# The edge stage of a GNN layer: five stretches of edges side by side on the five ring slots, and another first step

## The chip, the cores and the metric

One core of a Trainium2 chip runs one program, written by hand for each engine: TensorE (PE), VectorE (DVE), ScalarE (ACT), GpSimd (POOL) and SyncE (SP), which only issues DMAs. The metric is the device time of one execution in microseconds. The engines meet through semaphores: `wait_ge(s, n)` holds an engine until the count is n, `then_inc` raises it when an instruction is done (by 16 for a DMA that has landed).

## What is computed

A layer over 1250 nodes of 512 features and 20000 edges, then a mixture of experts over the same rows. What matters here is the start:

```
dst = min(int(1250 * uniform(20000) ** 2), 9999), sorted;  src reordered with it
xn  = layernorm(x)
msg = relu(xn[src] + edge_attr)              # 20000 x 512, f32
agg = segment_sum(msg, dst, 1250)
h   = xn + agg
h   = relu(h @ W1 + b1) @ W2 + b2;  h = xn + h;  batch norm over the nodes
x   = x + h
x   = x + moe(layernorm(x))                  # router, 8 experts, the best 2 per row
```

Because dst is sorted, consecutive edges go to the same or neighbouring nodes; because it is drawn as a square, small node numbers get many edges and large ones few.

## The kernel before, in words

The nodes are ten tiles of 128. The edges are cut into 40 steps (NSTEP) of 512 (STEP), the last of 32 edges. A step has four columns (J) of 128 edges, one edge per partition and column. A step's edge features lie in slot r of the ring `ea`, and its gathered rows of xn in slot r of the ring `xg`; each ring has five slots (RING). Eight rounds (ROUNDS) of five steps make the 40. Step g is handled at position g, on slot g mod 5.

Each step passes these engines:

- **SP** loads 1 MB of edge features (`load_edges`, L265 to L269). Loads 0 and 1 go out at once, loads 2, 3 and 4 after the rows of xn have been written to DRAM (`s_xnd`, L274), and every later one when TensorE has signalled that the step five positions earlier is done (`s_step`, L279 and L283). Behind the last edge load stand the loads of W1 and W2 (L290).
- **GpSimd** gathers the rows xn[src] by four indirect DMAs, one per column (`gathers`, L355 to L359). It waits for `s_xgp`: that ScalarE has copied the step that held the slot.
- **ScalarE** copies the gathered rows to PSUM in two halves (`to_psum`, L455 to L462), each once the addition of the step before has released that half (`s_sum`), and later applies the relu in place in `ea` (`relu`, L464 to L466). Its order is copy(0), then for every g: copy(g+1), relu(g) (L468 to L478).
- **VectorE** adds the two in place in `ea` (`add`, L704 to L711), and in `segment` (L727 to L739), for each node tile that the step's edges touch, makes four one-hot matrices (L734) and adds the product of before from PSUM into the aggregate `agg` (`accumulate`, L725). Its order is add(0), add(1), then for every g: segment(g), add(g+2) (L742 to L748; L756 to L762 for the last round).
- **TensorE** multiplies, in `segment` (L1115 to L1129), for each of these node tiles the four one-hot matrices with the four columns of messages (L1125) and adds up in one of two PSUM banks. After the step a small matmul (L1129) raises `s_step`, behind all reads of the slot.

The number of node tiles of a step is not known when the program is built. The smallest and the largest dst of each step are turned into tile numbers on the chip (`span_v`), and `segment(g)` loops from the first tile to the last. So a step inside one tile has one product, and one that holds a boundary between two tiles has two.

Behind the last step, VectorE adds the last product into agg (L763, L725), and TensorE turns agg (L1071) and starts the first layer (L1077 to L1081), which needs W1 split into a rounded part (ScalarE, L482, behind the last relu) and a rest (`split_low(0)`, L753). In VectorE's order `split_low(0)` stands ahead of segment(39). Everything after this, two layers, batch norm, router and the experts, depends on the finished aggregate.

Of the kernel before, what the change touches and what calls it, by code (L numbers as in the profile page):

```python
# [13 lines left out]
P = 128  # L14
# [5 lines left out]
def gnn_moe_program(nc, x, src, dst, edge_attr, W1, b1, W2, b2, gamma, beta,  # L20
# [14 lines left out]
    J = 4  # L35
# [4 lines left out]
    RING = 5  # L40
# [38 lines left out]
    with ExitStack() as ctx:  # L79
# [165 lines left out]
        def within(n):  # L245
            return n if isinstance(n, int) else nc.s_assert_within(
                n, 0, CHUNK, skip_runtime_bounds_check_because="at most CHUNK chunks")

        def normed(engine, g, b):

            engine.wait_ge(s_xna, g + 1)
            engine.wait_ge(s_xnv, b - (g + 1))


        @block.sync
        def _(sp):
            for g, (a, b) in enumerate(GROUPS):
                if b < NT:
                    sp.dma_start(x_sb[:, a:b, :], xrows(x, a, b)).then_inc(s_xin[g], 16)
                else:  # L260
                    sp.wait_ge(s_padx, 1)
                    sp.dma_start(x_sb[0:LASTN, NT - 1, :], x[(NT - 1) * P:N, :]).then_inc(s_xin[g], 16)
            sp.wait_ge(s_ids, 64)

            def load_edges(g, r):  # L265
                sp.dma_start(ea[:, r, :, :],
                             edge_attr[bass.ds(g * STEP, STEP), :].rearrange("(p j) d -> p j d", j=J)
                             ).then_inc(s_ea[r], 16)

            AHEAD = 2  # L270
            for r in range(RING):
                if r == AHEAD:
                    sp.wait_ge(s_xnd, 16 * len(GROUPS))
                load_edges(r, r)  # L274
            with sp.Fori(1, ROUNDS - 1) as i:
                for r in range(RING):
                    g = i * RING + r
                    sp.wait_ge(s_step, g - RING + 1)
                    load_edges(g, r)  # L279
            for r in range(RING):  # L280
                g = NSTEP - RING + r
                sp.wait_ge(s_step, g - RING + 1)
                if g < NFULL:  # L283
                    load_edges(g, r)
                else:
                    sp.dma_start(ea[0:TAILP, r, 0, :], edge_attr[g * STEP:E, :]).then_inc(s_ea[r], 16)


            for i, w in enumerate((W1, W2)):
                sp.dma_start(raw[:, i, :].rearrange("p (k d) -> p k d", k=KD), w.rearrange("(k p) d -> p k d", p=P)  # L290
                             ).then_inc(s_w12[i], 16)


            def load_gu(e, q):
                for half, w in enumerate((w_gate, w_up)):
                    sp.dma_start(raw[:, q % SRING, :].rearrange("p (k t c) -> p k t c", k=KD, t=2)[:, :, half, :],
                                 w[e, :, q * MPP * P:(q + 1) * MPP * P].rearrange("(k p) c -> p k c", p=P)
                                 ).then_inc(s_raw[q % SRING], 16)

            def load_dn(e, c):  # L300
                r = (GUC + c) % SRING
                kk = KH // DC
                for half in (0, 1):
                    k0 = c * kk + half * kk // 2
                    sp.dma_start(raw[:, r, half * H:(half + 1) * H].rearrange("p (k d) -> p k d", d=D),
                                 w_down[e, k0 * P:(k0 + kk // 2) * P, :].rearrange("(k p) d -> p k d", p=P)
                                 ).then_inc(s_raw[r], 16)

            sp.wait_ge(s_w12l, 2)
            load_gu(0, 1)  # L310
            sp.wait_ge(s_ul, NC * KD)
            load_gu(0, 2)
            sp.wait_ge(s_l1, NC * KD)
            load_gu(0, 0)
            sp.wait_ge(s_x1, NT)
            sp.dma_start(xrows(out, 0, NT - 1), x_sb[:, 0:NT - 1, :]).then_inc(s_sum0, 16)
            sp.dma_start(out[(NT - 1) * P:N, :], x_sb[0:LASTN, NT - 1, :]).then_inc(s_sum0, 16)

            def rest(e):

                sp.wait_ge(s_wl, e * PARTW + 1)
                load_gu(e, 3)
                for c in range(DC):
                    sp.wait_ge(s_wl, e * PARTW + (c + 2))
                    load_dn(e, c)

            rest(0)
            with sp.Fori(1, NX) as e:
                for q in range(SRING):
                    sp.wait_ge(s_wl, e * PARTW - SRING + (q + 1))  # L330
                    load_gu(e, q)
                rest(e)

            sp.wait_ge(s_all, 1)
# [3 lines left out]
        def _(pool):  # L338
# [13 lines left out]

            def gathers(g, parts=P, width=J):  # L355
                for j in range(width):
                    pool.indirect_dma_start(xg[0:parts, g % RING, j, :], None, xn_dram[:, :],  # L357
                                            bass.IndirectOffsetOnAxis(ap=srcT[0:parts, g, j:j + 1], axis=0)
                                            ).then_inc(s_xg[g % RING], 16)  # L359

            pool.wait_ge(s_idx, 1)
            pool.wait_ge(s_xnd, 16 * len(GROUPS))
            for g in range(NSTEP):
                if g >= RING:
                    pool.wait_ge(s_xgp, (g - RING + 1) * HALVES)
                if g < NFULL:
                    gathers(g)
                else:
                    gathers(g, TAILP, 1)


            pool.wait_ge(s_sloti, 1)
# [51 lines left out]
        def _(act):  # L424
# [42 lines left out]

            act.wait_ge(s_turned, 1)  # L468
            to_psum(0, 0, 1)
            with act.Fori(0, ROUNDS - 1) as i:  # L470
                for r in range(RING):
                    to_psum((r + 1) % RING, i * RING + (r + 1), i + 1 + (r + 1) // RING)
                    relu(r, i * RING + (r + 1))
            for r in range(RING):
                g = NSTEP - RING + r
                if g + 1 < NSTEP:
                    to_psum((r + 1) % RING, g + 1, ROUNDS, J if g + 1 < NFULL else 1)
                relu(r, g + 1, J if g < NFULL else 1)  # L478
# [135 lines left out]
        def _(dve):  # L614
# [124 lines left out]
                    dve.reg_add(unit, unit, 1)  # L739

            dve.wait_ge(s_agg0, len(GROUPS))
            add(0, 0, 1)  # L742
            add(1, 1, 1)
            dve.wait_ge(s_spanv, 1)
            with dve.Fori(0, ROUNDS - 1) as i:
                for r in range(RING):
                    segment(i * RING + r)
                    add((r + 2) % RING, i * RING + (r + 2), i + 1 + (r + 2) // RING)  # L748
            def split_low(i):

                w, h = ((W1_l, W1_h), (W2_l, W2_h))[i]
                dve.wait_ge(s_w12h, i + 1)
                dve.tensor_tensor(w[:, :, :], raw[:, i, :].rearrange("p (k d) -> p k d", k=KD),  # L753
                                  h[:, :, :].bitcast(F32), ALU.subtract).then_inc(s_w12l, 1)

            for r in range(RING):  # L756
                g = NSTEP - RING + r
                if g == NFULL:
                    split_low(0)
                segment(g, J if g < NFULL else 1)  # L760
                if r + 2 < RING:
                    add(r + 2, g + 2, ROUNDS, J if g + 2 < NFULL else 1)  # L762
            accumulate(dve.snap(unit, min_val=1, max_val=NSTEP * NT + 1))  # L763
            products = dve.snap(unit, min_val=1, max_val=NSTEP * NT + 1)
            dve.wait_ge(s_acc, products + 1)
# [302 lines left out]
        def _(pe):  # L1068
# [46 lines left out]
            def segment(g, r, count, width=J):  # L1115
                lo, hi = (pe.value_load(span_v[0:1, k, bass.ds(g, 1)], min_val=0, max_val=NT - 1) for k in (0, 1))
                with pe.Fori(lo, hi + 1) as k:
                    u = pe.snap(unit, min_val=1, max_val=NSTEP * NT)
                    pe.wait_ge(s_msg, count)
                    pe.wait_ge(s_acc, u)  # L1120
                    acc = ps[:, bass.ds(u % 2, 1), :].rearrange("p a d -> p (a d)")
                    parts = P if width == J else TAILP
                    for j in range(width):
                        pe.wait_ge(s_hot, u * J - (J - 1) + j)
                        pe.matmul(acc, onehot[0:parts, j, :], ea[0:parts, r, j, :], start=(j == 0),  # L1125
                                  stop=(j == width - 1)).then_inc(s_seg, J // width)
                    pe.reg_add(unit, unit, 1)

                pe.matmul(ps[:, 2, 0:1], ident[:, :], ident[:, 0:1], start=True, stop=True).then_inc(s_step, 1)  # L1129

            pe.wait_ge(s_spanv, 1)
            with pe.Fori(0, ROUNDS - 1) as i:
                for r in range(RING):
                    segment(i * RING + r, r, i * RING + (r + 1))
            for r in range(RING):
                g = NSTEP - RING + r
                segment(g, r, g + 1, J if g < NFULL else 1)

            def turn_aggregate(a, b):
                for c in range(a, b):  # L1140
# [207 lines left out]
```

## Time and profile before

| what | value |
|---|---|
| median of 3 runs | 777.65 us (775.86 to 778.77) |
| the profiled execution, its own time | 776.03 us |
| its span, first to last instruction | 774.0 us |
| granted TensorE clock, mean over the span | 0.958 of full speed |
| busy TensorE, VectorE, ScalarE, GpSimd | 89%, 61%, 46%, 33% of the span |
| DMA | 161.8 MB, 209 GB/s on average |

The page divides the span into 40 slices of 19.35 us. The edge stage lies in slices 1 to 12, about 25 to 253 us. Times in the trace count from the start of the span. A matmul in f32 of the stage is recorded as two instructions, each with its own load of weights. In rows of instructions the line is that of kernel.py, and "idle before" with an arrow names what ended the engine's idle time. "issue" there means that nothing in the profile explains the wait.

### The profile page before, as it was taken

To read this page: it belongs to the slowest core of one execution; us is meant where nothing else is said; L and a number is where in the kernel's file an instruction comes from. 1 tells how busy PE (TensorE), PEld (TensorE's weight loads), DVE (VectorE), ACT (ScalarE), POOL (GpSimd) and SP (SyncE) were. 2 spreads that over 40 slices of the span, in tenths; PEclk is the share of its full clock that TensorE was granted. 3 is DMA by queue.
4 is the path that set the end of the run, shared out by engine and by line. 5 is a ranking of instruction groups with operands and counts; after the bars stand their busy time and mean duration, and the time that the engine had idled before them with its cause. 6 is when DMAs were issued, how large, how long until landed. Compare 5 with 4: busy or idle time off the path is not lost.

```text
span 774.0 us, 11882 instructions
## 1 busy us (share of the span) xinstructions
PE 692.0 (89%) x3331; PEld 538.6 (70%) x3332; DVE 468.6 (61%) x801; ACT 358.5 (46%) x406; POOL 252.9 (33%) x242
## 2 busy tenths in 40 slices
PE   0565899899999899994999999999999999999994
PEld 0432444344444788782897998989989899898993
DVE  7485969778887444768765654536555365554420
ACT  2485867778675341461362543425424254242410
POOL 1577777777730000000402504115042150421301
PEclk9979989999999899985999999999999999999998
DMA  8989999999992013063656734637346373462100
GB/s 293 354 261 403 400 402 405 402 401 404 403 389 103 1 55 107 4 224 109 220 186 215 242 110 168 210 135 243 108 159 219 135 246 109 149 227 81 43 1 34
DMA packets 72592, 161.80 MB, mean 209 GB/s; under 512 B 6361, under 2 KB 39145, under 8 KB 67576
## 3 DMA queue, kind: packets, MB, share of 16 engines
q1 hardware_dynamic: 51808, 98.52, 35.9%
q0 software_dynamic: 17888, 57.63, 20.3%
q10 hardware_dynamic: 2872, 5.37, 2.0%
q8 instruction: 11, 0.18, 0.1%
q14 instruction: 13, 0.11, 0.0%
HBM read 148.63 MB, written 13.51 MB: 209 GB/s over the span
## 4 chain that ended last, share of the span: by engine, by line
PE 68%; POOL 9%; DVE 8%; issue 6%; DMA 4%; ACT 2%; DVEq 2%; ACTq 0%; POOLq 0%
PE ps L1077 18%; PE ps L1081 17%; PE ps L1079 17%; PE ps L1125 11%; POOL xg L357 9%; PE ps L1071 3%; DMA xg<-xn_rows,srcT 2%; DVE stats L642 1%; PE ps L1220 1%; DVEq L729 1%; DVE onehot L734 1%; DVE gu_l L864 1%; DMA x_sb<-in_x_dram 1%; DVE dn_l L864 1%; DMA xn_rows<-xn 1%
## 5 line engine op out<-in xcount | busy, mean ns | idle before, releaser
L1125 PE MATMUL ps<-ea,onehot 128*128 128x512 f32 (+1 forms) x386 | 185.0, 629 | 32.5 <-DVE onehot L734 32.1
L357 POOL DMA_INDIRECT xg<-xn_rows,srcT x157 | 149.9, 955 | 69.6 <-issue 46.6
L1077 PE MATMUL ps<-rT_h,gu_h 128*128 128x352 f32 x512 | 165.3, 323 | 0.5 <-DVE rT_l L949 0.5
L1081 PE MATMUL ps<-rT_h,gu_l 128*128 128x352 f32 x512 | 165.6, 323 | 0.0
L1079 PE MATMUL ps<-rT_l,gu_h 128*128 128x352 f32 x512 | 164.8, 322 | 0.0
L1125 PEld LDWEIGHTS ps<-ea,onehot 128*128 128x128 f32 (+1 forms) x386 | 73.5, 199 | 113.6 <-issue 102.3
L398 POOL DMA_INDIRECT out_dram<-y_sb,target x24 | 25.7, 1072 | 284.2 <-DVE y_sb L966 281.2
L710 DVE TENSOR_TENSOR ea<-ea,ps 128x1024 f32<-128x1024 f32 (+1 forms) x79 | 92.2, 1208 | 25.4 <-ACT ps L461 25.4
L461 ACT COPY ps<-xg 128x1024 f32<-128x1024 f32 (+1 forms) x79 | 77.7, 1005 | 60.7 <-DMA xg<-xn_rows,srcT 31.7
L1077 PEld LDWEIGHTS ps<-rT_h,gu_h 128*128 128x128 f32 x512 | 96.2, 188 | 1.5 <-DVE rT_l L949 1.0
L1081 PEld LDWEIGHTS ps<-rT_h,gu_l 128*128 128x128 f32 x512 | 97.1, 190 | 0.0
L1079 PEld LDWEIGHTS ps<-rT_l,gu_h 128*128 128x128 f32 x512 | 96.4, 188 | 0.3
L864 DVE TENSOR_TENSOR gu_l<-raw,gu_h 128x2048 fp32r<-128x2048 f32 x32 | 73.7, 2302 | 35.4 <-ACT gu_h L508 31.4
L382 POOL DMA_INDIRECT rows<-x_rows,slot_i x24 | 37.6, 1565 | 150.3 <-DVE slot_i L940 142.3
L563 ACT CAST hT_h<-act_m 128x352 fp32r<-128x352 f32 x64 | 31.1, 487 | 116.3 <-DVE act_m L955 116.3
L466 ACT ACTIVATE ea<-ea 128x2048 f32<-128x2048 f32 (+1 forms) x40 | 75.0, 1874 | 4.3 <-DVE ea L710 4.3
L1077 PE MATMUL ps<-dn_h,hT_h 128*128 128x512 f32 (+1 forms) x192 | 76.8, 400 | 0.0
L1081 PE MATMUL ps<-dn_h,hT_l 128*128 128x512 f32 (+1 forms) x192 | 75.9, 395 | 0.0
L1079 PE MATMUL ps<-dn_l,hT_h 128*128 128x512 f32 (+1 forms) x192 | 75.5, 393 | 0.0
L508 ACT CAST gu_h<-raw 128x2048 fp32r<-128x2048 f32 x32 | 60.9, 1909 | 17.4 <-DMA raw<-in_L_ffn_w_up_dram 10.1
L508 ACT CAST dn_h<-raw 128x2048 fp32r<-128x2048 f32 x16 | 29.9, 1909 | 76.7 <-PE ps L1081 75.3
L966 DVE SCALAR_TENSOR_TENSOR y_sb<-ps,w_slot,old 128x512 f32<-128x512 f32 (+1 forms) x24 | 18.0, 749 | 74.2 <-PE ps L1081 74.2
(189 smaller groups left out, 856.8 us busy)
## 6 DMA issues: line engine op xcount, KB each, us to landing
ea<-in_edge_attr_dram SPq DMA_DIRECT2D x39, 1024.0 KB, 8.0
raw<-in_L_ffn_w_gate_dram SPq DMA_DIRECT2D x32, 512.0 KB, 3.8
raw<-in_L_ffn_w_up_dram SPq DMA_DIRECT2D x32, 512.0 KB, 5.4
raw<-in_L_ffn_w_down_dram SPq DMA_DIRECT2D x32, 512.0 KB, 4.3
xg<-xn_rows,srcT POOLq DMA_INDIRECT x157, 8.3
x_sb<-in_x_dram SPq DMA_DIRECT2D x3, 768.0 KB, 6.8
xn_rows<-xn ACTq DMA_DIRECT2D x3, 768.0 KB
out_dram<-x_sb SPq DMA_DIRECT2D x1, 2304.0 KB
```

Of the source, the lines that this page charges most:

```text
L357: pool.indirect_dma_start(xg[0:parts, g % RING, j, :], None, xn_dram[:, :], bass.IndirectOffsetOnAxis(ap=srcT[0:parts, g, j:j + 1], axis=0 ...
L382: pool.indirect_dma_start(rows[0:w, i, :], None, x2_dram[:, :], column(slot_i, n, i)).then_inc(s_rows[i], 16)
L461: act.copy(ps[:, 4 + h * HJ:4 + h * HJ + n, :], xg[:, r, h * HJ:h * HJ + n, :]).then_inc(s_xgp, HALVES if width < J else 1)
L466: act.activation(ea[:, r, 0:width, :], ea[:, r, 0:width, :], ACT.Relu).then_inc(s_msg, 1)
L508: act.copy((gu_h + dn_h)[q][:, :], raw[:, q % SRING, :]).then_inc(s_wh, 1)
L563: act.copy(hT2_h[:, m, :], act_m[:, m % 2, :]).then_inc(s_hh, 1)
L710: dve.tensor_tensor(ea[:, r, h * HJ:h * HJ + n, :], ea[:, r, h * HJ:h * HJ + n, :], ps[:, 4 + h * HJ:4 + h * HJ + n, :], ALU.add).then_inc ...
L864: dve.tensor_tensor((gu_l + dn_l)[q][:, :], raw[:, q % SRING, :], (gu_h + dn_h)[q][:, :].bitcast(F32), ALU.subtract).then_inc(s_wl, 1)
L1077: pe.matmul(o, lh, rh, start=first, stop=False, skip_group_check=True)
L1079: pe.matmul(o, lh, rl, start=False, stop=False, skip_group_check=True)
L1081: ins = pe.matmul(o, ll, rh, start=False, stop=last, skip_group_check=True)
L1125: pe.matmul(acc, onehot[0:parts, j, :], ea[0:parts, r, j, :], start=(j == 0), stop=(j == width - 1)).then_inc(s_seg, J // width)
```

## The change

Step numbers now run along the slots: slot r holds the steps r·8 to r·8+7, one in each round, so that the five slots work on five stretches of the edge list that lie eight steps apart. The function `step(i, r) = i + r * ROUNDS` gives the step of round i on slot r, and loads, gathers, tile spans and one-hots go by it; all counts of semaphores go by the position 5i + r as before. The step of 32 edges stays last.

Around it, three things change. The order at the start: ScalarE does copy(0), relu(0), copy(1), and VectorE add(0), segment(0), add(1); behind that the order of both is as before. On SP, loads 3 and 4 now wait until the gathers of the first step have landed. And the small matmul behind each step is in f16 with one column of weights, in place of f32 with 128.

```diff
+        def step(i, r):
+            return i + r * ROUNDS
...
             for r in range(RING):
                 if r == AHEAD:
                     sp.wait_ge(s_xnd, 16 * len(GROUPS))
-                load_edges(r, r)
+                elif r == AHEAD + 1:
+                    sp.wait_ge(s_xg[0], 16 * J)
+                load_edges(step(0, r), r)
             with sp.Fori(1, ROUNDS - 1) as i:
                 for r in range(RING):
-                    g = i * RING + r
-                    sp.wait_ge(s_step, g - RING + 1)
-                    load_edges(g, r)
+                    sp.wait_ge(s_step, i * RING - RING + (r + 1))
+                    load_edges(step(i, r), r)
...
-            for g in range(NSTEP):
-                if g >= RING:
-                    pool.wait_ge(s_xgp, (g - RING + 1) * HALVES)
-                if g < NFULL:
-                    gathers(g)
-                else:
-                    gathers(g, TAILP, 1)
+            for i in range(ROUNDS):
+                for r in range(RING):
+                    g = step(i, r)
+                    if i:
+                        pool.wait_ge(s_xgp, ((i - 1) * RING + r + 1) * HALVES)
+                    if g < NFULL:
+                        gathers(g, r)
+                    else:
+                        gathers(g, r, TAILP, 1)
...
             to_psum(0, 0, 1)
+            relu(0, 1)
+            to_psum(1, 1, 1)
             with act.Fori(0, ROUNDS - 1) as i:
                 for r in range(RING):
-                    to_psum((r + 1) % RING, i * RING + (r + 1), i + 1 + (r + 1) // RING)
-                    relu(r, i * RING + (r + 1))
-            for r in range(RING):
+                    to_psum((r + 2) % RING, i * RING + (r + 2), i + 1 + (r + 2) // RING)
+                    relu((r + 1) % RING, i * RING + (r + 2))
+            for r in range(1, RING):
...
             dve.wait_ge(s_agg0, len(GROUPS))
+            dve.wait_ge(s_spanv, 1)
             add(0, 0, 1)
+            segment(0)
             add(1, 1, 1)
-            dve.wait_ge(s_spanv, 1)
             with dve.Fori(0, ROUNDS - 1) as i:
                 for r in range(RING):
-                    segment(i * RING + r)
                     add((r + 2) % RING, i * RING + (r + 2), i + 1 + (r + 2) // RING)
+                    segment(step(i, r + 1) if r + 1 < RING else step(i + 1, 0))
...
-            for r in range(RING):
+            for r in range(1, RING):
                 g = NSTEP - RING + r
+                if r + 1 < RING:
+                    add(r + 1, g + 1, ROUNDS, J if g + 1 < NFULL else 1)
                 if g == NFULL:
                     split_low(0)
-                segment(g, J if g < NFULL else 1)
-                if r + 2 < RING:
-                    add(r + 2, g + 2, ROUNDS, J if g + 2 < NFULL else 1)
+                segment(step(ROUNDS - 1, r), J if g < NFULL else 1)
...
-                pe.matmul(ps[:, 2, 0:1], ident[:, :], ident[:, 0:1], start=True, stop=True).then_inc(s_step, 1)
+                pe.matmul(ps[0:1, 2, 0:1], ones[:, 0:1], ones[:, 0:1], start=True, stop=True).then_inc(s_step, 1)
...
             with pe.Fori(0, ROUNDS - 1) as i:
                 for r in range(RING):
-                    segment(i * RING + r, r, i * RING + (r + 1))
+                    segment(step(i, r), r, i * RING + (r + 1))
             for r in range(RING):
                 g = NSTEP - RING + r
-                segment(g, r, g + 1, J if g < NFULL else 1)
+                segment(step(ROUNDS - 1, r), r, g + 1, J if g < NFULL else 1)
```

## Rows read from the trace of the kernel before

**Rows 1.** The page: GB/s per slice, group of the products, issue of edge loads

```profile
GB/s 293 354 261 403 400 402 405 402 401 404 403 389 103 1 55 107 4 224 109 220 186 215 242 110 168 210 135 243 108 159 219 135 246 109 149 227 81 43 1 34
...
L1125 PE MATMUL ps<-ea,onehot 128*128 128x512 f32 (+1 forms) x386 | 185.0, 629 | 32.5 <-DVE onehot L734 32.1
...
ea<-in_edge_attr_dram SPq DMA_DIRECT2D x39, 1024.0 KB, 8.0
```

**Rows 2.** Line L357, GpSimd's gathers: durations, first and last start; wait for copies (us, times)

```profile
L357 POOL DMA_INDIRECT xg<-xn_rows,srcT x157: 875/946/1265, 25.5 to 222.0; - x157
...
  ACT ps L461: 0.9, 3
```

**Rows 3.** Gathers' time to landing: window 25 to 140 us, then 190 to 230 us

```profile
DMA to landing us min/median/max: 3.5/7.5/10.9
...
DMA to landing us min/median/max: 8.2/9.6/11.6
```

**Rows 4.** The chain that ended last, 140 to 183 us: start us, us, what

```profile
140.12 10.93 DMA xg<-xn_rows,srcT
...
164.82 3.68 PE ps L1125 x8
...
172.46 3.68 PE ps L1125 x8
...
176.25 7.00 PE ps L1125 x16
```

**Rows 5.** Windows, products alone: window, length, PE busy (records), PEld, clock, DMA share, GB/s

```profile
75.00:100.00 25.00, 21.75 (x45) 8.68 (x46) 0.95 1.02 403
...
200.00:225.00 25.00, 24.22 (x55) 9.73 (x53) 1.00 1.02 403
```

**Rows 6.** Waits, total us, times, longest: 25 to 150 us (two rows), 150 to 253 us (two)

```profile
ACT ps L461 <- DMA xg<-xn_rows,srcT: 28.7, 10, 5.8
PE ps L1125 <- DVE onehot L734: 27.3, 11, 12.5
...
PE ps L1125 <- DVE onehot L734: 5.2, 11, 2.1
ACT ps L461 <- DMA xg<-xn_rows,srcT: 3.0, 2, 2.6
```

**Rows 7.** Timeline of the first step: start us, us, engine line op, [idle before]

```profile
37.12 1.96 ACT L461 COPY ps<-xg 128x1024 f32<-128x1024 f32 x2 [4.34 <-DMA xg<-xn_rows,srcT]
38.27 2.35 DVE L710 TENSOR_TENSOR ea<-ea,ps 128x1024 f32<-128x1024 f32 x2 [10.80 <-ACT ps L461]
...
41.77 1.91 ACT L466 ACTIVATE ea<-ea 128x2048 f32<-128x2048 f32 x1
...
44.58 6.33 PE L1125 MATMUL ps<-ea,onehot 128*128 128x512 f32 x8 [12.48 <-DVE onehot L734]
...
50.75 0.28 PE L1129 MATMUL ps<-ident 128*128 128x1 f32 x2
```

**Rows 8.** Windows: PE, PEld, DVE, ACT, POOL busy (instructions), granted clock, DMA share, GB/s

```profile
44.00:48.00 4.00, 3.42 (x4) 1.51 (x5) 3.81 (x7) 3.37 (x3) 3.08 (x4) 0.50 0.75 213
...
100.00:120.00 20.00, 17.77 (x41) 8.05 (x40) 15.55 (x28) 15.52 (x13) 15.21 (x16) 0.89 1.02 400
...
245.00:249.00 4.00, 4.00 (x12) 1.85 (x12) 2.83 (x8) 3.07 (x3) 0.00 (x0) 1.00 0.01 2
...
257.00:261.00 4.00, 3.31 (x8) 2.67 (x9) 0.54 (x1) 0.00 (x0) 0.00 (x0) 0.50 0.00 0
```

**Rows 9.** Timeline of the end of the stage

```profile
246.47 3.69 ACT L482 CAST W_h<-raw 128x2048 fp32r<-128x2048 f32 x2
...
248.66 2.29 DVE L753 TENSOR_TENSOR W_l<-raw,W_h 128x2048 fp32r<-128x2048 f32 x1
...
251.35 1.11 PE L1125 MATMUL ps<-ea,onehot 32*128 32x512 f32 x2
...
252.77 0.69 DVE L725 TENSOR_TENSOR agg<-agg,ps  x1 [0.54 <-PE ps L1125]
```

## What it was expected to do

> **What bounds the kernel now.** I read the page's slices first: from slice 3 (58 us) to slice 11 (232 us) the core moves about 400 GB/s in every slice, so this stretch, the edge stage, is where the change can act [rows 1]. The stage has 40 steps of 512 edges, and three things run at nearly one pace there. I looked at each on its own.
>
> GpSimd issues 157 gathers, the first at 25.5 and the last at 222.0 us: 196.5 us over 156 intervals is 1.26 us each, 5.04 us for a step of four. It waited 0.9 us in all for a free slot [rows 2]. It already runs as fast as it can issue, and nothing in the change alters that, so 222.0 stays.
>
> The queues carry 1.05 MB of edges and 1.05 MB of gathered rows a step. At 403 GB/s that is 5.2 us, a little slower than the gathers are issued, which is why a gather takes longer to land late in the stage: 7.5 us in the middle of the range in the first half, 9.6 us near the end [rows 1, 3].
>
> TensorE is the third. The reference draws dst as 1250·u² and sorts it, so node tile t begins at edge 20000·sqrt(128t/1250): at steps 12.5, 17.7, 21.7, 25.0, 28.0, 30.6, 33.1, 35.4 and 37.5. Each of these nine steps holds two node tiles and needs two products. The count agrees: 39·4 + 1 + 9·4 = 193 matmuls, recorded twice each, is the x386 of the page [rows 1]. A product is a block of eight records of 3.7 us, a doubled step one of sixteen of 7.0 us, and two single steps start 7.64 us apart (164.82, 172.46), so a single step is 3.82 us with its signal [rows 4]. Averaged over 40 steps, the busy 185 us [rows 1] are 4.6 us a step, below 5.04; but the first twelve steps are all single and seven of the last fifteen are doubled. The windows show it: 45 records in 75 to 100 us, 55 in 200 to 225 [rows 5]. In the waits, ScalarE waited 28.7 us for gathers before 150 us and 3.0 us after it; TensorE was idle for 27.3 us ahead of its products before and 5.2 us after [rows 6]. And the chain that ended last goes over from a gather (landed at 151) to products and stays with them block after block, sixteens among them [rows 4]. **So the first half waits for rows, the second half for TensorE**, and the stage ends at 253.46 us (last addition into agg, 252.77 + 0.69) [rows 9], 31 us after the last gather was issued.
>
> **The change, part by part.**
>
> *The order of the steps.* Slot r takes steps 8r to 8r+7, so round i works on steps i, i+8, i+16, i+24, i+32. The doubled steps 12, 17, 21, 25, 28, 30, 33, 35, 37 come at positions 21, 7, 27, 8, 23, 33, 9, 19, 29. None is left in the last six positions, and the number of products is the same. TensorE then keeps up wherever single steps (3.8 us with the signal) follow at 5.04 us, and the end is set by the last gather plus the drain of one step.
>
> Last full step's gathers: the fourth is issued one interval ahead of the last, at 220.7. With the 9.6 us of the late stage it lands at 230.3 [rows 2, 3]; with the stage's own ends (8.2 and 11.6) at 228.9 to 232.3. As edges are now asked for at the full 5.04 us pace until the end (before, at TensorE's slower one), the queues are fuller: 5.2 − 5.04 = 0.16 us a step over the last 16 steps would add 2.5 us. I take 232.
>
> Drain, by durations of the first step and of the last ones [rows 7, 9]: copy and first half of the addition 1.1, rest of the addition 2.35, the small copy of the tail step that stands ahead of the relu 0.7, relu 1.9, hand-over 0.3: the product starts at +6.4 and ends at +10.1. The tail step's one-hot stands behind the cast of W1 (1.85, half of the 3.69 of two) and the subtraction W_l (2.29), in that order on ScalarE and VectorE; they were hidden by the backlog on TensorE and now lie in the path: relu of the tail +7.0, cast +8.9, W_l +11.2, one-hot +11.6, tail product 1.1 and last addition with its gap 1.0: +13.7. So the stage ends at 232 + 13.7 = 245.7, **7.8 us sooner** than 253.5.
>
> The other side of the ledger: positions 7, 8 and 9 are doubled in a row. They need 3·7.3 = 21.9 us where 15.1 us of rows arrive: a lag of 6.8 us, which single steps make up at 5.04 − 3.8 = 1.2 us each, thus in six, before position 19. The ring (five slots) holds edge loads back by that much for a while; gathers go on. At the worst 6.8 us without edges' share, half of 403 GB/s, is 1.4 MB or 3.4 us of queue time; nothing, if the requests already queued cover it. I take 0.5.
>
> *The first step alone.* Before, relu(0) stood behind the copy of step 1, and one-hots behind its addition: relu at 41.8, product at 44.6, signal at 50.8 [rows 7]. Now relu(0) follows its own addition, done at 38.3 + 2.35 = 40.6, is ready at 42.6 instead of 43.7, and the one-hots are no longer behind a second addition: with hand-overs the product starts at 43 instead of 44.6, 1.6 us sooner. *Loads 3 and 4 behind the first gathers:* these gathers share the queues with one load and not three, so they land between the fourth's issue (25.5 + 3·1.26 = 29.2) plus the shortest landing of 3.5 us, 33, and the 37.1 of before [rows 2, 3, 7]; I take 34, 3 us sooner. Together the first signal comes some 5 us sooner, and loads 5 to 8, which hang on the signals, with it. In the hole at 44 to 48 us only 213 GB/s were moved [rows 8]; 5 us at 190 GB/s more is 0.95 MB, 2.4 us of queue time. But GpSimd's 222.0 is not moved by this. It can only shorten the landing late in the stage, at most back to the 8.2 of rows 3. I count 0.5 us of gain, between 0 and 2.4. Loads 3 and 4 go out some 9 us later, at 34, and with 8.0 us to landing [rows 1] they are there at 42 to 44. Step 3's addition needs the gathers of four steps, issued until 25.5 + 16·1.26 = 45.6: nothing. The added wait stands on SP, with only loads behind it, the next of which needs the first signal anyway. The wait for the spans, now ahead of the first addition, is for VectorE's own earlier result: nothing.
>
> *The step signal.* Two fp32 weight loads with two matmuls become one of f16, 1 column. A second product adds 7.00 − 3.68 = 3.3 to 3.4 us, a single step takes 3.82: some 0.4 us a step are the signal and the change of blocks [rows 4]. The new one can't cost less than nothing and has no reason to cost more than the old: 0 to 0.4 us saved a step. Off the path while TensorE waits; on it about once or twice at the end: 0.2 us.
>
> *Clock.* TensorE now idles in every step until the end. Where it idled before, the granted clock fell at times: 0.50 at 44 to 48 us, after 12.5 us idle, against 1.00 at 245 to 249 [rows 8]. 0.50 is 1.2 GHz. A last product at that level takes up to 6.3 in place of 3.7 us [rows 7]. The stage behind already begins with the low one: 0.50 at 257 to 261, which doesn't get worse. I take 0.5 us, between 0 and 5 (two products). The Trainium skill ("TensorE: Matmul & The Clock Gate", the part on the HAM clock gate) says that the gate halves the clock when the engine has lately had little to do and opens again when it is busy; by it, the cost is that of the clock rival below.
>
> Sum: −7.8 + 0.5 − 0.5 − 0.2 + 0.5 = **−7.5 us**. Everything behind the stage hangs on its end, is bound by TensorE in one chain, and is unchanged: it moves as a whole. The profiled execution took 776.0 us (span 774.0); it becomes 768.5. The median of the runs is 777.65, 1.6 us above it, so 770.2.
>
> **The rivals.**
> - *Clock or crowding at the end.* TensorE drops to 1.2 GHz in the last positions, or the queue's lag is 3 us longer (the trio at positions 7 to 9 and the fuller queues together). For it: single steps with idle time between them in the first half, where the mean clock of 100 to 120 us was 0.89 [rows 8]. Against: positions 34 to 38 are busy three quarters of the time. Gain 7.5 − 4.5 = 3: 774.7.
> - *The hole is closed and the lag stays small.* L = 228.9, no clock loss: 228.9 + 13.7 = 242.6, gain 10.9: 766.8.
> - *Five far streams cost bandwidth (slower).* Loads that overlap were neighbours and now lie 8.4 MB apart. From 25 us on, 37 loads and 156 gathers are 79.7 MB, 198 us at 403 GB/s: with 25, some 4 us of hole and 2 us of landing, 229. There is no slack in this. If the rate falls below 374 GB/s (7%), rows arrive after 244 and the stage ends 4 us later than now; at 360 it is 221 + 31 + 13.7 = 266, 12 us slower: 790. Against: gathers of random rows already run beside the loads at this rate, and each load is 1 MB in one piece. The Trainium skill ("DMA: Bandwidth & Descriptors", Specifications) gives an HBM limit of about 358 GB/s a core; by that, the change would be slower, but the 400 of nine slices [rows 1] stand against it.
> - *The order changes nothing*, as another wait sets the second half: 777. Against it stand rows 4 and 6.
>
> **How the numbers follow.** Forecast (gain 5 to 9.5) 0.62; clock or crowding 0.22; hole closed 0.08; far streams 0.04; nothing 0.04. A difference under 0.5% (3.9 us) can't be told from none by a measurement of this kernel. The crowding case is split by that bound, half on each side; of the forecast nearly all lies above it. Faster 0.62 + 0.08 + 0.10 = 0.80; within 0.15 (the rest of crowding, and nothing); slower 0.05. Range: from the closed hole, 766, to the far end of crowding (clock 5 us, lag 3 us: gain 0.5), 777.
>
> **What the profile after would show.** Last gather still issued near 222; GpSimd's waits for copies still about 1 us; products in 225 us to the end fewer; end of the stage at 244 to 247; TensorE's idle time ahead of its products spread over both halves; W_l directly ahead of the last one-hot; the first product near 40 and the hole at 44 to 48 us filled. The forecast is wrong if gathers are issued later (slots blocked), if GB/s falls under 390 in the slices, or if the stages behind 253 grow.

## The result, and the profile after

The changed kernel takes 773.74 us (median of 20 runs, 771.56 to 777.40) against 777.27 us of the kernel before beside it: ratio 0.9961, interval 0.9947 to 0.9974, a gain of 3.0 us by the ratio and 3.5 by the medians. A gain of 7.5 was forecast, for a median of 770.2. The profiled execution took 774.89 us (span 772.8). Of all executions here and in the table below, one (1416.69 us, of e14) was slow and is left out, so that e14's median is over five.

The page, with the rows that answer to [rows 1] (MB moved and waits as before, lines shifted by the edit; L1135 is the product, L1139 the signal, L362 the gather, L468 ScalarE's copy, L719 the addition, L473 the relu, L743 the one-hots, L734 the addition into agg):

```profile
GB/s 292 300 339 379 384 339 411 400 402 405 402 405 171 0 55 109 1 287 66 231 180 191 243 110 176 203 135 243 109 162 216 136 247 109 145 232 81 43 1 34
...
L1135 PE MATMUL ps<-ea,onehot 128*128 128x512 f32 (+1 forms) x386 | 185.5, 629 | 30.1 <-DVE onehot L743 22.3
...
ea<-in_edge_attr_dram SPq DMA_DIRECT2D x39, 1024.0 KB, 8.1
```

The number of products is the same, but the queues no longer run at 400 GB/s from slice 3 on: slices 3 to 5 (58 to 116 us) have 379, 384 and 339. That is below 390, which the prediction named as a sign that it is wrong. The gathers are issued as ever, to 222.2 us, with hardly a wait for copies (2.4 us), and those from 190 to 230 us land later than before (10.7 us in the middle of the range against the 9.6 of [rows 3]):

```profile
L362 POOL DMA_INDIRECT xg<-xn_rows,srcT x157: 871/946/1460, 25.2 to 222.2; - x157
...
  ACT ps L468: 2.4, 8
...
DMA to landing us min/median/max: 9.1/10.7/13.6
```

The windows of the start and of the trio of doubled steps (columns as in [rows 8]). Before, the hole was at 44 to 48 us, which now has 343 GB/s; instead there is one at 28 to 36 (before: 424 and 402 GB/s), where loads 3 and 4 are held back, and one at 100 to 110 (before: 400):

```profile
28.00:32.00 4.00, 3.58 (x23) 2.34 (x21) 0.00 (x0) 3.15 (x7) 2.84 (x4) 1.00 0.85 289
32.00:36.00 4.00, 0.00 (x0) 0.00 (x0) 1.67 (x2) 2.46 (x3) 3.09 (x4) 0.94 0.78 241
44.00:48.00 4.00, 0.41 (x2) 0.08 (x1) 2.72 (x3) 3.22 (x4) 3.02 (x4) 1.00 0.93 343
...
100.00:110.00 10.00, 9.59 (x23) 4.16 (x24) 7.92 (x17) 6.24 (x6) 7.70 (x8) 1.00 0.87 307
```

The start in the timeline, to be held against [rows 7]:

```profile
33.19 1.96 ACT L468 COPY ps<-xg 128x1024 f32<-128x1024 f32 x2 [0.69 <-DMA xg<-xn_rows,srcT]
...
38.94 5.38 PE L1135 MATMUL ps<-ea,onehot 128*128 128x512 f32 x8 [7.11 <-ACT ea L473]
43.84 1.96 ACT L468 COPY ps<-xg 128x1024 f32<-128x1024 f32 x2 [5.21 <-DMA xg<-xn_rows,srcT]
44.25 0.17 PE L1139 MATMUL ps<-ones 128*1 128x1 f16 x1
...
50.91 6.22 PE L1135 MATMUL ps<-ea,onehot 128*128 128x512 f32 x8 [6.49 <-DVE onehot L743]
```

The first product starts 5.6 us sooner and the first signal comes at 44.3 instead of 50.8. But the gathers of the step at position 1 are there only at 43.8, TensorE idles 6.5 us, and the second product ends at 57.1, 2.5 us *later* than before (50.89, where the second product started then, plus one product of 3.7 is 54.6).

The chain that ended last (columns as in [rows 4]):

```profile
125.24 14.89 DMA xg<-xn_rows,srcT
140.24 1.02 ACT ps L468
...
144.51 5.39 PE ps L1135 x8
150.00 7.08 PE ps L1135 x16
...
161.36 7.08 PE ps L1135 x16
...
172.72 7.08 PE ps L1135 x16
...
222.33 7.08 PE ps L1135 x16
...
245.06 3.63 PE ps L1135 x8
248.79 1.09 PE ps L1135 x2
...
250.17 0.70 DVE agg L734
```

The chain crosses from a gather to TensorE at 144 us, with a gather that took 14.9 us, and stays on TensorE, but for short steps of VectorE, up to the last addition, which ends at 250.9 (before: 253.5). The doubled steps at positions 19, 21, 23, 27, 29 and 33 are all in this part. So in this kernel TensorE did *not* keep up with the rows in the second half.

### The profile page after: what moved, and what is told of

Same layout as the page of the kernel before. It is cut to its first block, busy times and chain, and to the rows that moved or that the text cites. A ratio compares the mean times of both kernels' runs of the same rounds, so it can differ in the third digit from the quotient of the medians.

```text
span 772.8 us, 11809 instructions
## 1 busy us (share of the span) xinstructions
PE 693.3 (90%) x3291; PEld 528.7 (68%) x3292; DVE 468.7 (61%) x801; ACT 358.7 (46%) x406; POOL 256.1 (33%) x242
## 4 chain that ended last, share of the span: by engine, by line
PE 70%; DVE 7%; POOL 7%; DMA 7%; issue 5%; ACT 2%; DVEq 1%; ACTq 0%; SPq 0%; POOLq 0%
PE ps L1087 18%; PE ps L1091 17%; PE ps L1089 17%; PE ps L1135 13%; POOL xg L362 7%; DMA xg<-xn_rows,srcT 4%; PE ps L1081 3%; PE ps L1230 2%; DVE stats L651 1%; DMA raw<-in_L_ffn_w_down_dram 1%; DVE onehot L743 1%; ACT ps L468 1%; DMA x_sb<-in_x_dram 1%; DVEq L738 1%; DMA xn_rows<-xn 1%
## 5 line engine op out<-in xcount | busy, mean ns | idle before, releaser
L1135 PE MATMUL ps<-ea,onehot 128*128 128x512 f32 (+1 forms) x386 | 185.5, 629 | 30.1 <-DVE onehot L743 22.3
L362 POOL DMA_INDIRECT xg<-xn_rows,srcT x157 | 150.3, 957 | 69.4 <-issue 45.1
L1135 PEld LDWEIGHTS ps<-ea,onehot 128*128 128x128 f32 (+1 forms) x386 | 73.4, 198 | 111.4 <-issue 101.7
L719 DVE TENSOR_TENSOR ea<-ea,ps 128x1024 f32<-128x1024 f32 (+1 forms) x79 | 92.2, 1207 | 25.5 <-ACT ps L468 25.1
L468 ACT COPY ps<-xg 128x1024 f32<-128x1024 f32 (+1 forms) x79 | 78.0, 1006 | 59.8 <-DVE ea L719 32.7
L389 POOL DMA_INDIRECT rows<-x_rows,slot_i x24 | 39.5, 1647 | 147.8 <-DVE slot_i L950 139.5
L473 ACT ACTIVATE ea<-ea 128x2048 f32<-128x2048 f32 (+1 forms) x40 | 75.0, 1874 | 2.2 <-DVE ea L719 2.2
```

The source lines that it names most:

```text
L362: pool.indirect_dma_start(xg[0:parts, r, j, :], None, xn_dram[:, :], bass.IndirectOffsetOnAxis(ap=srcT[0:parts, g, j:j + 1], axis=0)).then ...
L389: pool.indirect_dma_start(rows[0:w, i, :], None, x2_dram[:, :], column(slot_i, n, i)).then_inc(s_rows[i], 16)
L468: act.copy(ps[:, 4 + h * HJ:4 + h * HJ + n, :], xg[:, r, h * HJ:h * HJ + n, :]).then_inc(s_xgp, HALVES if width < J else 1)
L473: act.activation(ea[:, r, 0:width, :], ea[:, r, 0:width, :], ACT.Relu).then_inc(s_msg, 1)
L719: dve.tensor_tensor(ea[:, r, h * HJ:h * HJ + n, :], ea[:, r, h * HJ:h * HJ + n, :], ps[:, 4 + h * HJ:4 + h * HJ + n, :], ALU.add).then_inc ...
```

## The experiments

e7, e9 and e11 leave work out and are not in the table. The end of the edge stage, where not said otherwise, is the end of the last addition into agg in the one profile of a kernel. All kernels with the same work behind the stage spent between 518.5 and 524.0 us from there to the end of the span, though nothing in that part differs. So the time of one execution says little on a difference of 2 us; the medians do. The stage end repeats better: the three kernels that were profiled twice agree within 0.1 to 0.6 us.

| kernel | order | loads 3, 4 wait | early relu | signal | stage end | median | ratio to before, interval |
|---|---|---|---|---|---|---|---|
| before | edge list | no | no | f32 | 253.5 | 777.3 | |
| changed | stretches | yes | yes | f16 | 250.9 | 773.74 | 0.9961 (0.9947 to 0.9974) |
| changed, e13 | stretches | yes | yes | f16 | 250.8 | 774.13 | 0.9966 (0.9948 to 0.9984) |
| e1, e15 | stretches | no | no | f32 | 249.7, 249.1 | 771.70, 772.08 | 0.9932 (0.9905 to 0.9960), 0.9944 (0.9924 to 0.9963) |
| e2, e14 | stretches | no | yes | f16 | 248.2, 247.6 | 770.91, 769.11 | 0.9923 (0.9904 to 0.9941), 0.9915 (0.9890 to 0.9940) |
| e3 | spread | yes | yes | f16 | 252.0 | 774.15 | 0.9957 (0.9941 to 0.9974) |
| e4 | edge list | yes | yes | f32 | 256.9 | 776.04 | 0.9983 (0.9964 to 1.0003) |
| e5 | reversed | no | yes | f16 | 249.0 | 771.29 | 0.9937 (0.9915 to 0.9960) |
| e6 | stretches | yes | yes | f32 | 249.8 | 773.25 | 0.9951 (0.9929 to 0.9974) |
| e8 | reversed | no | no | f32 | 249.6 | 771.66 | 0.9936 (0.9915 to 0.9957) |
| e10 | stretches | yes | no | f32 | 248.5 | 773.23 | 0.9951 (0.9933 to 0.9969) |
| e12 | stretches | for position 1's gathers | yes | f16 | 253.2 | 774.64 | 0.9966 (0.9945 to 0.9988) |

**e1, the order alone.** The changed kernel with the start of before (`add(0), add(1), segment(0)`; `to_psum(1)` ahead of `relu(0)`), without the wait of the loads, and with the signal of before.

> The new order of the steps alone: start, waits of the loads and f32 step signal as in the kernel before. End of the edge stage (last addition into agg): before 253.5 us, changed kernel 250.9. Theory A (the trio of doubled steps at positions 7 to 9 backs up the ring, the queues run short at 90 to 110 us, the later burst of loads makes the gathers of positions 17 to 19 late, and the doubled steps from 19 on leave no time to catch up): the start is not what matters, so the end is at 250 to 252 and the time 2 to 3 us below before. Rival B (the new start cost what the order brought: loads 3 and 4 crowd the gathers of step 1): without it the end is at 246 to 248, time 5 to 7 us below before.

Stage end 249.7, 5.5 us less time than the kernel before. The time is in rival B's range and not in theory A's; the stage end lies between the two, nearer to A's. The order alone brings more than the whole change.

**e2, without the wait of the loads.**

```diff
-                elif r == AHEAD + 1:
-                    sp.wait_ge(s_xg[0], 16 * J)
```

> The changed kernel, with loads 3 and 4 issued at once again (relu of the first step ahead and f16 signal stay). Theory A: stage ends at 250 to 251.5, same time as the changed kernel within 1 us. Rival B: gathers of step 1 land near 39 instead of 43.8, TensorE has no pause at 44 to 51 us, and the stage ends at 246 to 248.

Stage end 248.2, and 2.8 us less time than the changed kernel; the intervals of the two ratios do not meet. That is on the side of B, 0.2 us outside its range.

**e3, doubled steps spread evenly.**

```diff
-            return i + r * ROUNDS
+            a = [0, 3, 1, 2, 4][r]
+            if a in [2, 3]:
+                return i * -1 + (a * ROUNDS + ROUNDS - 1)
+            return i + a * ROUNDS
```

> The changed kernel with the five stretches put on other slots (0, 3, 1, 2, 4) and stretches 2 and 3 walked backwards, so that the nine doubled steps come at positions 6, 9, 13, 16, 19, 22, 29, 31, 33, with no two in a row. All else is as in the changed kernel. Theory A: the queues' hole at 90 to 110 us is filled (390 GB/s or more), TensorE's waits at 130 to 150 us shrink, and the stage ends at 245 to 247.5, 3.5 to 6 us before the changed kernel's 250.9. Rival B, and rival C (the bytes alone set the end, whatever the order): end at 250 to 251.5.

Stage end 252.0, time as the changed kernel's. Theory A, that the trio at positions 7 to 9 is the cause, has fallen: without a trio it is no better. The window of 100 to 110 us is filled (402 GB/s), but the ten us ahead of it have 320.

**e4, the start alone**, in the order of the edge list: the changed kernel with `return i * RING + r` and the f32 signal.

> The kernel before, in its own order of steps and with its f32 signal, with the new start alone: relu and one-hots of the first step ahead, loads 3 and 4 behind the first gathers. Theory A: the first product starts at 39 instead of 44.6 us but the lead is gone by position 6, and the stage ends at 253 to 255, no gain. Rival B: it costs, end at 256 to 258. If the start brings its lead to the end: 248 to 250.

Time 776.0; the interval of the ratio includes 1, so no gain is shown. The stage end, 256.9, would be rival B's, but the one profile is of the slowest run (781.4 us).

**e5 and e8, reversed.** The doubled steps come early, so that little is left for TensorE late: e5 on e2, e8 on e1.

```diff
-            return i + r * ROUNDS
+            if isinstance(i, int) and (i, r) == (ROUNDS - 1, RING - 1):
+                return NSTEP - 1
+            return i * -RING + (NSTEP - 2 - r)
```

> The kernel of e2 (changed kernel, loads 3 and 4 at once) with the steps walked from the last full one to the first: position p handles step 38 - p, the step of 32 edges stays last. The doubled steps come at positions 1, 3, 5, 8, 10, 13, 17, 21, 26. Theory A has fallen with e3. Theory D: while TensorE waits, its product of position p starts 4.3 us after the gathers of p+1 have landed; from there on it can't end before the rest of its work, 3.8 us a step and 3.45 more for each doubled one still to come. In the changed kernel this is 149.9 (position 19) + 20 steps and 6 doubled, thus 248 to 250. What counts is how many doubled steps are left, not how evenly they lie. With the last doubled step at 26 the largest such sum is 241 to 245, so the stage ends at 241 to 246 and the time is 3 to 6 us below that of e2 (770.9). Rival C (bytes and landing set the end for any order): end at 247 to 249, as e2.

> The kernel before in every point but the order: steps from the last full one to the first, as in e5, with the old start and the f32 signal. Theory D: end of the stage at 242 to 247, against 249.7 in e1, time 2 to 5 us below that of e1 (771.7). Rival C: 248 to 250.

Stage ends 249.0 and 249.6, times 771.3 and 771.7: as e2 and e1, and theory D's ranges (241 to 246, 242 to 247) were missed. Theory D gave the bound of TensorE rightly for the changed kernel, but taking this bound away brought nothing: another one stands right behind it.

**e7 and e11, one product a step.** `dve.Fori(lo, lo + 1)` and `pe.Fori(lo, lo + 1)` in place of `hi + 1`, in the changed kernel (e7) and in the one before (e11). The nine second products are left out; the different sums also change the later stages, so only the edge stage is compared.

> The changed kernel in which each step makes the product of its first node tile only: the second products of the nine doubled steps are left out, so their edges of the next tile are not summed. It shows where supply alone ends the stage. Theory D: the last gathers land at 230 to 233 as ever, and the stage ends at 240 to 244, 7 to 11 us before the changed kernel. Rival C (supply ends the stage already): 249 to 251.

> The kernel before, in its own order, making only the first product of each step (the nine second products are left out, so their edges are not summed). It gives the floor that supply sets under the kernel before, that is the most that any order of the steps could bring it. Theory C: stage end at 247 to 250, so at most 4 to 6 us under the 253.5 of before. The prediction took 245.7 for what the change would reach; if that was reachable, the end here is 242 to 246.

With 40 products in place of 49 (314 records in place of 386) the stage ends at 249.3 and 248.0, and theory D (240 to 244) has missed again. **This is about the floor that supply sets**, the arrival of the gathered rows, and all kernels with a new order and without the wait lie near it, at 247.6 to 249.7. It is not supply alone: in e7 the product at 230.6, behind a pause of 2.5 us, took 5.3 us instead of 3.7, and TensorE worked from there to the end without one. An estimate from these rows: up to 1.6 us of the 249.3 are the clock's. The timeline of e11 at its end (L461 is ScalarE's copy there, L1125 the product, L725 the addition into agg):

```profile
229.69 1.96 ACT L461 COPY ps<-xg 128x1024 f32<-128x1024 f32 x2 [2.51 <-DMA xg<-xn_rows,srcT]
...
234.13 3.68 PE L1125 MATMUL ps<-ea,onehot 128*128 128x512 f32 x8
234.31 1.96 ACT L461 COPY ps<-xg 128x1024 f32<-128x1024 f32 x2 [0.81 <-DMA xg<-xn_rows,srcT]
...
238.41 3.69 PE L1125 MATMUL ps<-ea,onehot 128*128 128x512 f32 x8 [0.49 <-DVE onehot L734]
...
242.09 3.68 PE L1125 MATMUL ps<-ea,onehot 128*128 128x512 f32 x8
...
247.31 0.69 DVE L725 TENSOR_TENSOR agg<-agg,ps  x1 [0.55 <-PE ps L1125]
```

ScalarE still waits for gathers here: those of step 37 are there at 229.7, those of 38 at 234.3, and from there to the stage end at 248.0 it takes 13.7 us. The prediction took 232 for this landing. Its 13.7 for the drain is met to the tenth, but by luck, as the path is another one. Step 37's one-hots stand behind step 38's addition, and its relu behind step 38's copy, so the landing of step 38 holds up the product of step *37* until 238.4. From there TensorE runs without a pause, and step 38's product starts at 242.1, 7.8 us after the landing and not 6.4. In the same window as [rows 3] the gathers of e11 took this long:

```profile
DMA to landing us min/median/max: 9.3/12.7/13.5
```

The same 13.7 us lie between the last wait for gathers and the stage end in e1 (236.0 to 249.7), e2 (234.5 to 248.2) and e14 (233.9 to 247.6).

**e9, half of the edges' bytes.** In rounds 1 to 6 only two of a step's four columns of edge features are loaded (`ea[:, r, 0:HJ, :]`); the other two keep what the slot held.

> The changed kernel with only two of the four columns of edge features loaded in rounds 1 to 6 (30 loads of 0.5 MB in place of 1 MB; the other two columns keep what the slot held, so those messages are not the right ones). All instructions on the engines stay. Theory C as it stands after e7 (the stage can't end before about 249 us in any order, because 79.7 MB have to pass queues that lose 8 us at the start, and the last gathers land at 233): with 15.7 MB fewer the gathers land 4 to 6 us after their issue, the last full one at 225 to 228, and the stage ends at 239 to 244. If it is the landing itself, or the hand-overs between the engines, and not the bytes: 248 to 251.

Stage end 244.4, 6.5 us sooner, a little above the range. Gathers in the same window land 6.5 us after their issue, and between 100 and 200 us the queues move 312 GB/s instead of 393. So the bytes do set the landing, and with it the floor, as far as one profile shows; what is left is TensorE's own chain of doubled steps, which starts sooner (position 19 at 140.8 instead of 149.9).

**e6, the f32 signal in the changed kernel.**

```diff
-                pe.matmul(ps[0:1, 2, 0:1], ones[:, 0:1], ones[:, 0:1], start=True, stop=True).then_inc(s_step, 1)
+                pe.matmul(ps[:, 2, 0:1], ident[:, :], ident[:, 0:1], start=True, stop=True).then_inc(s_step, 1)
```

> The changed kernel with the step signal in f32 with 128 columns of weights, as before. In the part that TensorE bounds (from 150 us on) a single step takes 3.72 to 3.78 us with the f16 signal in the changed kernel and 3.73 with the f32 one in e1, so the f16 signal saves nothing: end of the stage at 249 to 251, as with it (250.9). If it saved the 0.2 to 0.4 us a step of the prediction's upper bound, the end would be 4 to 8 us later, at 255 to 259.

Stage end 249.8, time 773.25: the f16 signal brings nothing that can be measured.

**e10, the wait of the loads alone with the order** (e1 plus the two lines that e2 takes out).

> The new order of steps with the old start and the f32 signal, as e1, and of the changed start only the wait of loads 3 and 4 for the first gathers. Of the kernels with the new or the reversed order, those with that wait took 773.7 (changed), 773.3 (e6) and 774.2 (e3), those without it 770.9 (e2), 771.3 (e5), 771.7 (e1, e8). If the wait costs by itself, 773 to 775 us here, stage end 250 to 252 against 249.7 in e1. If it was only its meeting with the early relu: 771 to 772.5.

773.23 is in the range for a cost of its own, but the intervals overlap with those of e1 and e15, and the stage end (248.5) is sooner than theirs. With the old start the wait costs 0.5 to 1.5 us by the ratios, which is not told from nothing. The question was put again for the changed kernel, in runs beside each other and with a longer wait (e12: `s_xg[1]` in the place of `s_xg[0]`).

> The changed kernel with loads 3 and 4 behind the gathers of the second step in place of the first. If holding the loads back costs (theory W: bytes that could have passed while the queues carried gathers alone are missing later, about 0.2 MB for each us of delay, and the queues set the floor), 5 to 9 us more of delay cost 2 to 4 us: 775.5 to 778 us. If it doesn't cost by itself: 773 to 774.5, as the changed kernel.

> The changed kernel once more, beside the others of this group. 773.0 to 774.5 us; stage end within 2 us of 250.9, which shows how much a single profile says.

> The kernel of e2 once more. Theory W: 770.5 to 772 us, 1.5 to 3 below e13. If the wait costs nothing: within 1 us of e13.

> The kernel of e1 once more: 771 to 772.5 us. If the early relu and the f16 signal bring anything by themselves, e14 is below it by over 1 us; otherwise within 1 us.

The changed kernel took 774.13, without the wait 769.11, and the intervals of the ratios do not meet (0.9948 to 0.9984, 0.9890 to 0.9940). Both pairs of profiles agree: position 19, where the last chain of doubled steps begins, starts at 149.9 and 149.8 with the wait, at 145.9 and 145.1 without. (With the old start it does not tell them apart: 148.3 in e10 with the wait, 149.4 in e1 and 146.9 in e15 without.) So the wait costs 3 to 4 us in the changed kernel, by the ratios of e2 and e14. That a longer one costs in proportion (theory W) is not borne out: e12 is at 774.6, below the theory's 775.5. The rows of e14 show what the wait does to the signals (windows, then timeline; L466 is ScalarE's copy, L1133 the product, L1137 the signal):

```profile
28.00:32.00 4.00, 3.80 (x20) 2.83 (x19) 0.00 (x0) 2.75 (x6) 2.94 (x4) 1.00 0.99 415
32.00:36.00 4.00, 0.43 (x4) 0.19 (x2) 0.00 (x0) 0.81 (x2) 3.09 (x4) 0.80 1.01 411
44.00:48.00 4.00, 4.00 (x6) 1.54 (x5) 4.00 (x4) 3.46 (x4) 2.89 (x4) 0.50 0.74 213
```

```profile
42.44 1.94 ACT L466 COPY ps<-xg 128x1024 f32<-128x1024 f32 x2
42.84 6.29 PE L1133 MATMUL ps<-ea,onehot 128*128 128x512 f32 x8 [10.41 <-ACT ea L471]
...
49.06 0.17 PE L1137 MATMUL ps<-ones 128*1 128x1 f16 x1
49.33 3.69 PE L1133 MATMUL ps<-ea,onehot 128*128 128x512 f32 x8
...
52.96 0.17 PE L1137 MATMUL ps<-ones 128*1 128x1 f16 x1
```

The first signal comes 4.8 us later than in the changed kernel, the second 4.1 us sooner (52.96 against 57.05), and loads 6, 7 and 8 hang on the second to fourth. In the changed kernel SP issues four loads, 6 to 9, within 12 us:

```profile
57.41 11.68 SPq L270 DMA_DIRECT2D ea<-in_edge_attr_dram  x4
```

In both profiles of the changed kernel the gathers of position 7 are copied at 75 to 77 us, in e2 and e14 at 71. That the burst of loads delays these gathers fits the rows; it was not tried by itself.

## Why the prediction was wrong

**What held.** The second half of the kernel before was bound by TensorE, by the doubled steps: without the second products its stage ended 5.5 us sooner (e11). The order moved them as worked out; gathers were issued until 222; the far streams cost no bandwidth (400 to 411 GB/s in the slices from 116 to 232 us). The figure of the Trainium skill ("DMA: Bandwidth & Descriptors", Specifications) of about 358 GB/s a core, half of what the page gives for two cores, therefore doesn't bound this stage, with one core at work. The sign was right.

**Where the 5.2 us went.** The stage was to end at 245.7 and ended at 250.9. The floor lies 2.3 us higher than taken (e11: 248.0), and the wait of loads 3 and 4 costs 2.7 to 3.2 us of stage end (e2, e14).

**First failed step: "I take 232", the landing of the last full step's gathers.** The term counted the queues' surplus, 0.16 us a step, over the last 16 steps only. But the lag builds up from the start, wherever TensorE's signals keep the loads coming, and the start's hole is missing at the end: all kernels moved 298 to 317 GB/s from 24 to 60 us. By an estimate with 305 that is 36·(1 − 305/403) = 8.8 us of queue time where the ledger had "some 4"; that the bytes set the landing is what e9 shows. The landing is at 234.3 (e11; 233.9 to 236.0 in e1, e2 and e14), the floor at 248.0 to 249.3 and not at 245.7. The drain behind the landing had the right size, 13.7 us, by the path given under e11 and not by the one that the prediction added up. Under the kernel before there were about 253.5 − 248.0 = 5.5 us to be had by an order, not 7.8. The order alone measured 4.4 and 5.3 us of time by the ratios (e15, e1): it took nearly all of it.

**Second: "TensorE then keeps up".** It was argued from the mean over 40 steps and from the last six positions. (The count "seven of the last fifteen" is a slip: by the prediction's own list it is six. The sum doesn't use it.) Between positions 19 and 33 six of fifteen steps are doubled, 3.8 + 0.4·3.4 = 5.2 us a step, more than 5.04: a lag taken into that part is not made up in it. That is why the chain is TensorE's from 144 us on in the changed kernel, 1.6 us above e7. Without the wait the lag is smaller, and the step does hold: in e14 the last full steps wait for gathers again (233.9 us). The trio at 7 to 9 was priced at 0.5; the hole at 100 to 110 us moves when it is spread (e3), but that brought nothing.

**Third: loads 3 and 4 behind the first gathers, counted as "nothing" against and part of 0.5 us for.** It costs 3 to 4 us of time (e2 against the changed kernel, e14 against e13). This is the largest of the misses. The step looked at step 3's addition alone. What came late was the step at position 1: its gathers share the queues with the two loads that were held back and are there at 43.8 instead of 39.9 (e1: 39.7). TensorE idles, and the second product runs at the lower clock (6.2 us), so that the signals from the second on are later though the first is 6.5 us sooner.

**The early relu** was priced within that 0.5; with the f16 signal and without the wait it brings 0.7 and 2.3 us of time by the ratios (e2 to e1, e14 to e15) and 1.5 us in the stage end in both, which the intervals don't tell from nothing. With the wait it brings nothing: 773.25 (e6) against 773.23 (e10). **The signal** was priced at 0.2 and is worth nothing that can be measured. **The clock** was no loss at the end of the changed kernel: 1.00 from 200 us on, where TensorE hardly paused. Ahead of it the product at 144.5, on the chain, took 5.4 us; in the repeat e13 the one in its place took 3.7, and position 19 started at 149.8 all the same, so no cost of it is shown. **W_l** was not in the path: it ran from 246.1 to 248.3, beside the last full product (245.0 to 248.7).

In sum, the order brings 4.4 to 5.3 us, the early relu and the signal perhaps 0.7 to 2.3, the wait takes 3 to 4. That fits the 3 us measured, but the parts do not simply add up: with the old start the wait takes 0.5 to 1.5. Of the rivals the crowding one comes nearest: its 774.7 is 1 us from the median. Of its two mechanisms the lag of the queues is borne out, though not by the trio, and the clock at the end is not.

It stays open how exactly the wait costs what it does (by the burst of loads, or by the second product at the low clock), why its length doesn't matter, and why it costs less with the old start. The fastest version is e2 and e14, the change without the wait: 769.11 and 770.91 us, 0.9915 to 0.9923 of before.

## What to carry to other kernels

When a stage goes from one bound to another in its middle, take the bound away for a moment (here: one product a step) before pricing a cure: the floor beneath was some 5.5 us down, not 7.8, and no order that was tried ended more than 0.4 us below it. A mean over a stage doesn't say that an engine keeps up; add up the work that is left from each point on, and compare it with the supply at that point. And a transfer that is held back so that another lands sooner will meet a third one later: price it there too, with the signals that hang on it. Check, too, that a term that comes out right does so by the path that was added up.

## What the runs showed of the hardware

- An f16 signal of one column of weights behind f32 products is no cheaper than an f32 one of 128. Its weight load takes 0.08 us instead of 0.19, but stands idle for longer ahead of it:

```profile
233.53 0.08 PEld L1139 LDWEIGHTS ps<-ones 128*1 128x1 f16 x1 [0.76 <-issue]
```

  Before, the same place read `0.19 PEld L1129 ... [0.24 <-issue]`. The f32 load starts 0.43 us ahead of its own matmul (217.09 and 217.52 in the kernel before), while the product's last matmul still runs; the f16 load starts together with its matmul (both 233.53). Steps take 3.7 to 3.8 us with either.
- With gathers alone, the queues are busy for 0.74 of the time at 213 GB/s (44 to 48 us in e14), with loads beside them at 403 GB/s for 1.02. An estimate from these two rows: at the same 1.26 us a gather, some 0.73 of the 1.02 is the gathers' and 0.29 the loads', for about as many bytes. So bytes of gathers of 2 KB rows take more queue time than those of the loads.
- The time behind the edge stage, where the kernels with all their work do not differ, varied by 5.5 us between profiles (518.5 to 524.0 us).
